# First of four stages of a two-layer attention and FFN kernel: one key group moved from odd to even slots, value tiles and first slot reordered, end of the stage reordered

**Profiler page.** The page is one execution under the profiler, slowest core; times in us unless marked ns, Lnnn a source line. Parts: engine busy times, 40 slices in busy tenths (PEclk is TensorE's granted clock), DMA queues, the critical chain, the costliest instruction groups (busy, mean ns, idle before and its releaser), DMA issues.

```text
span 711.6 us, 23628 instructions
## 1 busy us (share of the span) xinstructions
PE 678.8 (95%) x9273; PEld 571.7 (80%) x9273; DVE 521.4 (73%) x1607; ACT 401.5 (56%) x902; POOL 435.8 (61%) x572
## 2 busy tenths in 40 slices
PE   8989999999999999999999989999999999998885
PEld 7778898888989889889888978788888888885544
DVE  5867677578568478676775666778887878778996
ACT  2534464554644644536446444565766666766896
POOL 3597587487497388487487524555645646642775
PEclk9999999999999999999999999999999999998999
DMA  9511101201101200110210020000000000000011
GB/s 266 131 40 36 38 1 39 66 3 47 37 10 32 67 25 22 37 31 2 67 32 3 32 79 7 11 7 7 11 6 8 5 4 9 0 2 1 24 45 53
DMA packets 26767, 23.84 MB, mean 33 GB/s; under 512 B 7148, under 2 KB 23356, under 8 KB 26680
## 3 DMA queue, kind: packets, MB, share of 16 engines
q1 hardware_dynamic: 25864, 22.25, 11.2%
q10 hardware_dynamic: 816, 0.36, 0.2%
HBM read 10.25 MB, written 2.10 MB: 17 GB/s over the span
## 4 chain that ended last, share of the span: by engine, by line
PE 83%; DVE 9%; issue 3%; ACT 3%; DMA 1%; POOL 0%; SPq 0%; ACTq 0%; DVEq 0%
PE bank L1342 9%; PE bank L1362 8%; PE bank L1316 8%; PE bank L1208 6%; PE bank L2006 6%; PE bank L2039 4%; PE bank L1209 4%; PE bank L1210 4%; PE bank L1353 4%; PE bank L1324 4%; PE bank L1259 2%; PE bank L2024 2%; PE bank L1270 2%; DVE f_h_max L2256 2%; PE bank L1980 1%
## 5 line engine op out<-in xcount | busy, mean ns | idle before, releaser
L748 POOL TENSOR_TENSOR a_turned<-a_turned,a_rope 128x512 f32<-128x512 f32 x63 | 81.7, 1298 | 19.6 <-DVE a_turned L864 19.6
L749 POOL TENSOR_TENSOR a_qr<-a_straight,a_turned 128x512 f32<-128x512 f32 x64 | 81.8, 1279 | 4.9
L1072 ACT CAST a_qb<-a_qr 128x512 bf16<-128x512 f32 x64 | 38.6, 635 | 57.2 <-POOL a_qr L749 57.2
L1084 ACT COPY a_fold<-bank 112x128 bf16<-112x128 bf16 x30 | 8.0, 266 | 104.3 <-PE bank L1283 104.3
L1342 PE MATMUL bank<-a_vs,a_probs 77*64 77x65 f32 x2048 | 66.8, 223 | 0.0
L760 POOL TENSOR_TENSOR a_k_turned<-a_k_turned,a_rope 128x308 f32<-128x308 f32 x61 | 48.1, 788 | 30.2 <-DVE a_k_turned L874 30.2
L1342 PEld LDWEIGHTS bank<-a_vs,a_probs 77*64 77x64 f32 x2048 | 62.5, 137 | 5.0 <-issue 2.4
L1362 PE MATMUL bank<-a_wo,a_oTn 128*128 128x128 f32 x512 | 62.5, 275 | 0.0
L1362 PEld LDWEIGHTS bank<-a_wo,a_oTn 128*128 128x128 f32 x512 | 60.6, 192 | 0.9
L871 DVE TENSOR_TENSOR a_k_straight<-bank,a_rope 128x308 f32<-128x308 f32 x61 | 28.9, 473 | 43.2 <-PE bank L1210 42.2
L1316 PE MATMUL bank<-a_qr,a_kr 64*77 64x128 f32 x960 | 59.5, 273 | 0.0
(11 more groups left out here) (291 smaller groups left out, 1985.9 us busy)
## 6 DMA issues: line engine op xcount, KB each, us to landing
a_vs<-a_stage SPq DMA_DIRECT2D x16, 312.8 KB
out<-x_all SPq DMA_DIRECT2D x16, 128.0 KB, 1.8
x_all<-in_x_dram SPq DMA_DIRECT2D x7, 256.0 KB, 6.4
a_vs<-a_stage SPq DMA_DIRECT2D x4, 308.8 KB
a_mask_in<-in_mask SPq DMA_DIRECT2D x16, 77.0 KB, 4.2
a_wv<-in_ctx SPq DMA_DIRECT2D x16, 77.0 KB
a_ctx_in<-in_ctx SPq DMA_DIRECT2D x8, 128.0 KB
a_vs<-a_stage SPq DMA_DIRECT2D x4, 211.2 KB
```

Source lines behind the costliest of these rows:

```text
L748: steps.link(nc.gpsimd.tensor_tensor(tv, tv, rope[:, 1:2, :].broadcast_to([128, 4, S]), ALU.mult))
L749: nc.gpsimd.tensor_tensor(qr[P][:, 2 * k:2 * k + 2, :, :].rearrange("p t j s -> p (t j) s"), sv, tv, ALU.subtract if made else ALU.add).th ...
```

**Old kernel.**

| what | before |
|---|---|
| median of 3 runs | 717.55 us |
| lowest | 717.52 us |
| profiled execution, its own time | 713.36 us |
| profiled execution, span | 711.6 us |
| TensorE matmul busy | 678.8 us (95%) |
| VectorE busy | 521.4 us (73%) |
| ScalarE busy | 401.5 us (56%) |
| GpSimd busy | 435.8 us (61%) |
| chain of waits that ended last, on TensorE | 83% |
| mean granted clock of TensorE | 0.995 |

**Task.**

```python
def rope(x): ...                       # pairs of lanes turned by sine and cosine
Q = (layernorm(x) @ Wq).reshape(b, 128, 16, 64)
K = (ctx @ Wk).reshape(b, 77, 16, 64)
V = (ctx @ Wv).reshape(b, 77, 16, 64)
Q, K = rope(Q), rope(K)
attn = jnp.einsum('bqhd,bkhd->bhqk', Q / 8, K)
attn = jnp.where(mask[:, None] == 0, -INF, attn)
out = jnp.einsum('bhqk,bkhd->bqhd', softmax(attn), V).reshape(b, 128, 1024)
x = x + out @ Wo
...                                    # FFN with LoRA, second attention, second FFN
```

**Change tried.** In slots 5, 9, ... 25 the odd slot projects five key groups and not six, and the slot after it two and not one. In an odd slot that begins with a key group, the halves of the value tile stand one behind the first key group and one behind the second (before, both stood behind the third). In slot 0 both middle key groups and the third query group come ahead of the value tile. Batch 30 turns its maxima through `pa`; its first half of scores is multiplied in slot 29 behind the values, and the folds of batches 30 and 31 are functions of their own that come behind scores, turned rows or weights. ScalarE's and VectorE's orders follow; in the last pair ScalarE does the four exponentials in a row, and slot 30's output projection of batch 29 comes ahead of the maxima of batch 31.

```diff
-        KEYS[4 * q + 1] = (range(n + 1, n + 2), range(n + 2, n + 3), range(n + 3, n + 5), range(n + 5, n + 7))
-        KEYS[4 * q + 2] = (range(n + 7, n + 8), (), (), ())
+        KEYS[4 * q + 1] = (range(n + 1, n + 2), range(n + 2, n + 3), range(n + 3, n + 4), range(n + 4, n + 6))
+        KEYS[4 * q + 2] = (range(n + 6, n + 8), (), (), ())
...
-                    yield from (queries[:2] + first_half + middle[:1] + second_half + middle[1:] + queries[2:3] + late[:1]
-                                + queries[3:] + late[1:])
+                    yield from (queries[:2] + middle + queries[2:3] + first_half + second_half + late[:1] + queries[3:] + late[1:])
...
-                yield from (lead + second + middle[:1] + first_half + second_half + middle[1:] + later_first + rows
-                            + later_second + late)
+                yield from lead + first_half + second + second_half + middle + later_first + rows + later_second + late
+            if b + 1 < B - 1:
+                yield "T", b + 1
             if b + 1 < B - 2:
-                yield "T", b + 1
                 yield "S", b + 1
...
# VectorE, odd slot
-                for n in (*lead, *second_keys):
+                for n in lead:
                     rope_keys(n)
                 if more_pre(p):
                     masks(p + 2, P)
                 residual(b - 1)
-                for n in middle:
+                for n in (*second_keys, *middle):
                     rope_keys(n)
...
# ScalarE, slot 30
-                exps(b, (0,))
-                turned_out(b - 1, 0)
-                exps(b, (1, 2, 3))
-                turned_out(b - 1, 1)
+                exps(b, (0, 1, 2, 3))
                 next(second)
                 fold_in(b + 1)
...
# ScalarE, odd slot
                     for u in ahead_values(b):
-                        if not lead:
-                            values_in(u, 0)
+                        values_in(u, 0)
                         if later_values(b):
                             values_in(u, 1)
...
                 fold_in(b + 1)
-                if b + 1 < B - 2:
-                    turned_out(b, 0)
-                    turned_out(b, 1)
+                turned_out(b, 0)
+                turned_out(b, 1)
...
# TensorE
+        def folds(b, half):
+            if b < B - 1:
+                pe.wait_ge(a_free[TASK["T", b][0]], TASK["T", b][1] + 1)
+            for g in (2 * half, 2 * half + 1):
                 for i, h in enumerate(ST_HEADS[g]):
...
# slot 30
-                scores(b, P, j, 0)
+                folds(b, 0)
                 pe.wait_ge(a_free[0], t["first_tasks"][0])
                 t["ffn_weights"].turn(pe, pa[0])
                 scores(b, P, j, 1)
+                folds(b, 1)
                 next(second)
+                out_projection(b - 1)
                 score_maxima(b + 1, P, 1)
-                out_projection(b - 1)
...
# slot 0
+                if first:
+                    pe.wait_ge(keys_split, 2)
+                for n in middle:
+                    project_keys(n)
+                project_queries(p + 1, (2,))
                 for u in ahead_values(b):
                     project_values(u, 0)
-                if first:
-                    pe.wait_ge(keys_split, 2)
-                for n in middle[:1]:
-                    project_keys(n)
+                score_maxima(b + 1, P, 1)
                 for u in ahead_values(b):
                     project_values(u, 1)
-                for n in middle[1:]:
-                    project_keys(n)
-                project_queries(p + 1, (2,))
-                score_maxima(b + 1, P, 1)
...
# odd slot
-                for n in (*lead, *second_keys):
+                for n in lead:
                     project_keys(n)
-                if not lead:
-                    for u in ahead_values(b):
-                        project_values(u, 0)
+                for u in ahead_values(b):
+                    project_values(u, 0)
+                    if not lead:
                         project_values(u, 1)
                 out_projection(b - 1)
-                for n in middle[:1]:
+                for n in second_keys:
                     project_keys(n)
                 if lead:
                     for u in ahead_values(b):
-                        project_values(u, 0)
                         project_values(u, 1)
-                for n in middle[1:]:
+                for n in middle:
                     project_keys(n)
...
                 if b + 1 < B - 2:
                     all_scores(b + 1, 1 - P, 0)
+                else:
+                    scores(b + 1, 1 - P, 0, 0)
```

More of the change, by code:

```diff
@@ L619, in layer0_attention @@
     SM_BANK = (1, 2, 0)
-    FIRST_COUNT = lambda b: 2 * min(b, B - 2) + 4 * max(b - (B - 2), 0)
+    FIRST_COUNT = lambda b: 2 * b + max(b - (B - 2), 0)
     SM_COUNT = (lambda b: 2 * b, lambda b: 2 * b, FIRST_COUNT)
@@ L627, in layer0_attention @@
     ST_BANK = (0, 1, 2, 0)
-    ST_COUNT = (lambda b: FIRST_COUNT(b) + (1 if b < B - 2 else 2), lambda b: 2 * b + 1, lambda b: 2 * b + 1, lambda b: FIRST_COUNT(b) + 3)
+    ST_COUNT = (lambda b: FIRST_COUNT(b) + (1 if b < B - 1 else 2), lambda b: 2 * b + 1, lambda b: 2 * b + 1,
+                lambda b: FIRST_COUNT(b) + (2 if b < B - 1 else 3))
     ST_HEADS = ((0, 2, 4, 6), (1, 3, 5, 7), (8, 10, 12, 14), (9, 11, 13, 15))
@@ L1082, in fold_in @@
         def fold_in(b):
-            if b < B - 2:
+            if b < B - 1:
                 nc.scalar.copy(fold[:], full(act, ("T", b))[:].bitcast(BF16)[0:FOLD, 0:S]).then_inc(a_free[TASK["T", b][0]], 1)
@@ L1147, in slot @@
                     cast_keys(b + 1)
+                    cast_queries(p + 1, 1 - P, 0)
                     for u in ahead_values(b):
@@ L1150, in slot @@
                         values_in(u, 1)
-                    cast_queries(p + 1, 1 - P, 0)
                     if b > 0:
@@ L1156, in slot @@
                     for u in ahead_values(b):
-                        if not lead:
-                            values_in(u, 0)
+                        values_in(u, 0)
                         if later_values(b):
                             values_in(u, 1)
+                    if b == 1:
+                        cast_queries(p + 1, 1 - P, 1)
                     cast_queries(p + 1, 1 - P, 2)
@@ L1165, in slot @@
                     for u in ahead_values(b):
-                        if lead:
-                            values_in(u, 0)
                         if not later_values(b):
@@ L1176, in slot @@
                 fold_in(b + 1)
-                if b + 1 < B - 2:
-                    turned_out(b, 0)
-                    turned_out(b, 1)
-                if b == 0:
-                    cast_queries(p + 1, 1 - P, 1)
+                turned_out(b, 0)
+                turned_out(b, 1)
         slots(slot)
@@ L1297, in scores @@
                                      qr[P][e:e + 64, h // 2, j, :], start=i == 0, stop=False, skip_group_check=True)
-            for g in pair:
+        def folds(b, half):
+            if b < B - 1:
+                pe.wait_ge(a_free[TASK["T", b][0]], TASK["T", b][1] + 1)
+            for g in (2 * half, 2 * half + 1):
                 for i, h in enumerate(ST_HEADS[g]):
```

**Estimate beforehand.** TensorE was taken to bound the first attention, so only its idle time could change. 3.5 - 1.8 + 0.6 + 1.0 = 3.3 us less, of 717.55, gave 714.3 us, range 711.5 to 717.6.

**Outcome.** New time over old: 0.9972, so close to no change.

| what | before | after |
|---|---|---|
| median of 20 runs | 715.22 us | 713.03 us |
| lowest | 714.15 us | 712.3 us |
| ratio after to before, 95% interval | | 0.9972 [0.9959, 0.9985] |
| profiled execution, its own time | 713.36 us | 713.85 us |
| profiled execution, span | 711.6 us | 712.1 us |

In these runs the kernel after is 0.28% faster, which is 2.0 us with an interval of 1.1 to 2.9 us. The one profiled execution of after is nevertheless 0.5 us longer than that of before. The runs of one kernel lie in groups one to three microseconds apart, so a single trace has to be read for where its clock stood, before its span is compared.

The account below looks back on a forecast made before the run.

Parts of the forecast that it names:

- The odd slots: Odd slots with six key groups: shorter waits around the second value half and transposed rows, seven slots at about 0.5 us, 3.5 us.
- TensorE bounds the stage, and only its idle time can change: First attention: TensorE is busy almost throughout with unchanged products, so only its idle time, 8.3 us in all, can change.
- Slot 0: the wait of 1.2 us goes: Slot 0, ahead of the last key group: the 1.2 us should mostly go, net 0.6 us less.
- the wait of 0.34 us goes: Slot 13, ahead of the transposed rows: TensorE's 0.34 us wait for ScalarE to read the second value half should go.
- that of 0.39 us shrinks: Slot 13, ahead of the second value half: the 0.39 us wait should shrink to some 0.1 to 0.3 us.
- the moved key group costs 1.8: Six more even slots starting with two key groups: a 0.48 us wait each, up to 2.9 us, taken as 1.8.
- the scores fill the 0.67 us: End of the stage: first scores of batch 30 fill the 0.67 us wait, within a gain of 1.0 us.
- part of the 0.53 us: End of the stage: exponentials run without copies between them, saving part of a 0.53 us wait, within a gain of 1.0 us.
- a gain of 1.7: Odd slots and the slots behind: 3.5 us gained from shorter waits, less 1.8 us for the moved key group.

**Why the prediction was right in time and direction, and wrong in its terms.**

It said 714.3 us, 3.3 us less than before, by idle time of TensorE that goes. The time was 713.03 us and the ratio 0.9972, 2.0 us less. **The gain comes from slot 0 and from one cast of ScalarE that moved with it.** With this part of the change alone the kernel took 712.24 us, ratio 0.9972 [0.9957, 0.9987]. The rest of the change doesn't add to it: the odd slots alone made the kernel slower, 1.002 [1.0002, 1.0038], the end alone gave 1.0009 [0.9988, 1.003].

That the time came so near is in part luck. The odd slots, the largest part of the sum, came out with the other sign, and the forecast was counted from 717.55 us, the median of three runs, where the kernel before took 715.22 in the twenty beside the change.

- *TensorE bounds the stage, and only its idle time can change.* Right in the main: its busy time over the whole span stayed at 679 us (678.8 before, 679.0 after), and where a slot changed its length, waits came or went or the clock fell. Only at the end of the stage is most of the gain not in waits.
- *Slot 0: the wait of 1.2 us goes, net 0.6 us.* Right in kind, too small. At full clock slot 0 went from 17.71 to 16.84 us. Before, VectorE read the third query group and the row maxima (1.55 us) right ahead of the late key groups, and the last of these waited 1.22 us for it; now the query group stands ahead of the values, and the values and the maxima stand between it and the late key groups, so that VectorE is through in time.
- *What the prediction left out: slot 1.* It went from 15.39 to 14.87 us with slot 0's part alone. Before, ScalarE cast a query group (0.63 us) ahead of the first exponentials of slot 1, and TensorE waited 0.46 us for these ahead of its second key group. With the cast moved behind them the exponentials began 0.53 us earlier and the wait was gone. With slot 0 that is 1.4 us.
- *What the prediction left out: the clock.* In the old order the granted clock falls in some runs behind the waits of slot 0. In one trace, of a kernel with the old slot 0 and only the end of the stage changed, it fell to 0.50 behind the 1.22 us, and slot 0 took 20.84 us in place of 17.71. When the old order's waits were filled with products that nobody reads, slot 0 stayed as long as it was (17.73 us), but all 12 runs lay at 713.1 to 713.8 us, where 11 of 23 of the kernel before were at 714.5 and above: ratio 0.9983 [0.9968, 0.9997]. The new order doesn't prevent the fall (the profiled run had one behind waits of 0.81 and 0.35 us), but there it cost 1.0 us (17.88 against 16.84), as it ended within the slot. The two levels are 1.00 (2.4 GHz), where TensorE was busy, and 0.50 (1.2 GHz), behind the waits. The Trainium skill, TensorE: Matmul & The Clock Gate, "What's actually happening", says that "the default state is throttled, and activity releases the throttle"; the traces agree so far as the two levels go. In slot 0 of the profiled run after, value products of 512 columns start 0.43 us apart at the lower level (39.24, 39.67) and 0.24 apart behind it (41.80, 42.04). The Trainium skill, TensorE: Matmul & The Clock Gate, "Wait — 56ns, not 53.3ns?", gives 426.7 ns from start to start at 512 columns when cold, the lower level, and 215.7 when warm, the full one; the trace agrees within 0.03 us.
- *Odd slots: the wait of 0.34 us goes, that of 0.39 us shrinks, 3.5 us in seven slots; the moved key group costs 1.8.* This is the step that failed. The second wait stayed at 0.39 us and only moved to a key group, as VectorE reads a key group in 0.48 and 0.50 us, one behind the other, and a value half fills TensorE for only 0.7. The wait of 0.34 us went in six slots; in slot 1, which keeps its six key groups, it became 0.66 us, now for VectorE. The new wait of 0.48 us came in all six slots behind and not in some, 2.9 us. An odd slot and the one behind it became 0.19 us longer, six times 1.1 us, and slot 1 0.3 us: a loss of 1.4 us where a gain of 1.7 stood. With the value halves in their new places but the key group left where it was, the odd slots were worse still, 15.2 us against 14.85 before and 13.9 with it moved. So the order of the values lost 0.35 us a slot, and the moved group won 0.16 back.
- *The end: the scores fill the 0.67 us, with part of the 0.53 us 1.0 us.* 0.5 us by the trace (18.82 us against 19.32), and open in the timed runs. The scores did take the place of the wait of 0.67 us, but the time stood still elsewhere: four short waits, 0.67, 0.33, 0.53 and 0.63 us, became two of 1.04 and 1.01, 2.05 us in place of 2.16. The rest of the 0.5 us is in TensorE's busy time over this stretch (16.75 us against 17.16), for a reason that stays open. In two of the five traces with the new end the clock fell right behind the second of these waits, to 0.51 and 0.60 in the mean over 5 us; in none of the five with the old end did it. Whether that takes back the 0.5 us was not settled; the timed difference of this part is inside its interval.

The sum at full clock is 1.4 less, 1.4 more and 0.5 less, about half a microsecond less (711.0 us of span against 711.5). The 2.0 us of the result are more than that, and a second measurement of the whole change gave 1.000 [0.9983, 1.0017]. How often and where the clock falls differed from one set of runs to the next. So did the level: the quickest of the twenty runs of before took 714.15 us, and in the three later sets 712.85, 713.17 and 713.27, while the quickest of after took 712.30 and 712.69. So about a microsecond of the 2.0 rests on a level of the kernel before that no later set repeats, and the cause of that is open. What is shown is that slot 0's part gains 2.0 us alone, and that the change with its odd slots put back took 711.63 us beside 714.25, ratio 0.997 [0.9952, 0.9988].

**What to carry to other kernels.**

With two banks that take turns, a task waits for the reader of the task two back, so compare the reader's time for one task with TensorE's time for the next: tasks with the slow reader want fast-read or long tasks of TensorE between them, and a task moved to another place takes its wait along. Price such a move at both ends, by a slot that already has the order in question (slot 2 showed the 0.48 us, and all six slots paid it). In a kernel that is bound by TensorE, a wait can cost the clock behind it as well (3.1 us behind one of 1.22): look at the granted clock of short stretches in several traces before comparing spans. Filling the longest waits of slot 0 with idle products was enough here for the longer runs to be gone. And when a part of a change gains, look at the slots behind it too: more than a third of what slot 0's part gained at full clock came from a cast that moved out of the way of the next slot.

**What the hardware showed that was not expected.**

- TensorE was 95% busy over the span, and yet its granted clock went from 1.00 to 0.50 behind waits of about a microsecond in some executions: behind 1.22 us with 0.81, 0.29 and 0.35 us of waits in the nine microseconds ahead (slot 0, 3.1 us longer), and behind 1.01 us seven microseconds after one of 1.04. In other executions the clock stayed at 1.00 behind the same waits.
- The groups of runs of one kernel hang on those waits: the kernel before has runs near 713.4, 715 and 716.8 us in the later sets, and there was one group only, 713.1 to 713.8 us, once slot 0's two longest waits were filled. What makes the group at 715 no trace shows.
